# Latent attention with experts on one core: probability transfers issued from two queues, inverted sums stored in one piece

## The chip, the core and the metric

The kernel runs on one core of a Trainium2 chip. The metric is the time of one execution in device microseconds (us). TensorE (PE) multiplies, VectorE (DVE), ScalarE (ACT) and GpSimd (POOL) compute, and SyncE (SP) does nothing but wait and issue DMAs. Each engine runs its own instruction list in order; semaphores order the engines among each other.

## What is computed

Eight batches of 512 rows by 256 go through an attention layer with a low-rank latent, a layer norm, a layer of experts and a second layer norm. The change is in the attention:

```python
q = (x @ wq_a_w + wq_a_b) @ wq_b_w + wq_b_b          # 16 heads, 128 + 64 columns each
ckv = x @ wkv_a_w + wkv_a_b                           # latent of 64 columns, and 64 rotated ones
scores = jnp.einsum('bqhd,bkhd->bhqk', qf, kf) / math.sqrt(V_HD)
probs = jax.nn.softmax(scores.astype(jnp.float32), axis=-1).astype(qf.dtype)
out = jnp.einsum('bhqk,bkhd->bqhd', probs, v)
out = out.reshape(bs, seq_len, N_HEADS * V_HD)
return out @ wo_w + wo_b
```

## The kernel before

The attention works on **pairs** of heads, 8 pairs in each of 8 batches, so 64 steps of a software pipeline. All five engines walk the same list of steps (`walk`), and in step n they work on six pairs at once: S = n (scores), Q = n+1 (its query is made), R = n-1 (its probabilities are regrouped), T = n-2 (values), U = n-3 (scaling, split into a high and a low part), O = n-4 (output projection). A step has four blocks k = 0 to 3; block k is two tiles of 128 queries against 512 keys. k = 0, 1 belong to the first head of the pair, k = 2, 3 to the second.

- PE: scores of block k (`s_bank`, six matmuls; two PSUM buffers, so block k waits until ACT has read block k-2, semaphore `exp_done`). Behind block 0 come the projection of O and one product of the next query, behind blocks 1 and 2 another such product and a fourth of the values of T each (`values_of`, which waits for T's regrouped probabilities, semaphore `pt_set`), behind block 3 the other half of the values. The scores of the next step's block 0 wait for `q_lo_set[0]`.
- DVE: in each block first the row maxima (`neg_max`). In k = 0 then `scaled(U)` (divides the values' result by the row sums, `u_raw`), the query's `rot`, the 32x32 transposes of R's last block (`turn_block(R, 3)`, which raises `turned[3]`), and `inverse(R)` (reciprocal of the sums, transposed into `inv_t`). In k = 1 to 3 the query's `roped` and `turn_block(S, k-1)`, each of which waits for ACT's exponentials.
- ACT: exponentials of block k (two instructions, `probs`), which wait for the row maxima and for `turned` of two blocks earlier. Behind block 0 `u_high(U)`, behind block 2 the query's evacuation and `q_hi` of the first head, behind block 3 `q_hi` of the second.
- POOL: `q_lo` for each head, behind ACT's `q_hi`, and `u_lo`.
- SP: `regroup(S)` moves the transposed probabilities of a pair from `turn_b` to `probs_t` (both lie in the tensor `arena`) with 16 DMAs of 32 partitions by 4 KB, then takes the inverted sums through DRAM (`inv_scratch`) into `inv_b`, spread over 64 partitions for each head.

`turned[3]` of a pair comes in the step after its scores, and its values are wanted from the second block of the step after that. Some steps carry more. The step of pair 6 makes the next batch's latents (two waits of PE on ACT and DVE), pair 7 makes the next keys and values, and pair 3 of the next batch takes in the finished output (`residual`, `all_stats`). The experts follow behind the last pair; the change doesn't touch them.

Of the kernel before, what the change touches and what calls it, by code (L numbers as in the profile page):

```python
# [22 lines left out]
F32 = mybir.dt.float32  # L23
F32R = mybir.dt.float32r
ALU = mybir.AluOpType
# [3 lines left out]
P = 128  # L29
# [18 lines left out]
def program(nc, t, out):  # L48
    ctx = ExitStack()
    with ctx:  # L50
# [7 lines left out]
            return [sem(f"{name}{i}") for i in range(n)]  # L58

        x1_dram = nc.dram_tensor("x1_scratch", (BATCH, P, TT * DIM), F32, kind="Internal").ap()  # L60
        inv_dram = nc.dram_tensor("inv_scratch", (2, TILES, P), F32, kind="Internal").ap()


        s_bank = [ctx.enter_context(nc.psum_tensor(f"s_bank{i}", [P, 2, SEQ], F32)) for i in range(2)]
# [236 lines left out]
        @block.sync  # L301
        def _(sp):

            for dst, src, loaded in ((wqn, t["wqn"], m_loaded), (wkn, t["wkn"], m_loaded), (b_qn[:], t["b_qn"], m_loaded),
                          (wq_raw, t["wq_raw"], q_loaded), (b_q[:], t["b_q"], q_loaded),
                          (w_a[:], t["w_a"], k_loaded), (x_t[:], t["xT"][:, :, 0:SEQ], xt_loaded),
                          (b_a[:], t["b_a"], k_loaded), (rope[:], t["rope"], k_loaded),
                          (ident[:], t["ident"], k_loaded),
                          (wv, t["wv"], g_loaded), (wo, t["wo"], g_loaded), (b_v[:], t["b_v"], g_loaded),
                          (b_o[:], t["b_o"].to_broadcast([P, DIM]), g_loaded),  # L310
                          (x_b[:], t["x"][0], x_loaded)):
                sp.dma_start(dst, src).then_inc(loaded, 16)

            for dst, src in ((w_g[:], t["w_g"]), (b_g[:], t["b_g"].to_broadcast([P, EXPERTS])),
                             (b_pre[:], t["b_pre"]), (b_up[:], t["b_up"]), (b_down[:], t["b_down"]),
                             (before[:], t["before"].to_broadcast([P, EXPERTS * EXPERTS]))):
                sp.dma_start(dst, src).then_inc(small_loaded, 16)

            def regroup(S):

                sp.wait_ge(turned[3], S.n2)
                sp.wait_ge(pv, S.n2)
                for pi in range(4):
                    for g in range(4):
                        sp.dma_start(probs_t[32 * g:32 * g + 32, S.buf, pi * 1024:(pi + 1) * 1024],  # L325
                                     turn_b[32 * pi:32 * pi + 32, S.buf, g * 1024:(g + 1) * 1024])\
                            .then_inc(pt_set[S.buf], 16)

                sp.wait_ge(u_raw_set, S.n2)
                sp.wait_ge(inv_turned, S.n2)  # L330
                for pi in range(4):
                    sp.dma_start(inv_dram[S.buf, :, 32 * pi:32 * pi + 32], inv_t[32 * pi:32 * pi + TILES])\
                        .then_inc(inv_stored, 16)
                sp.wait_ge(inv_stored, S.count("stored", S.b * 512 + 64 * S.pair + 64))
                for h in range(2):
                    row = inv_dram[S.buf, TT * h:TT * h + TT].rearrange("(a c) q -> a (c q)", a=1)
                    sp.dma_start(inv_b[64 * h:64 * h + 64, S.buf], row.to_broadcast([64, SEQ]))\
                        .then_inc(inv_loaded[S.buf], 16)

            for p in range(4):  # L340
                regroup(Item(sp, 0, p))

            def x1_out(b, made):
                sp.wait_ge(x1_set, made)
                sp.dma_start(x1_dram[b], z[:].rearrange("p t d -> p (t d)")).then_inc(x1_stored, 16)

            with sp.Fori(0, BATCH - 1) as b:

                nb, made = sp.snap(b + 1), sp.snap(b + 2)
                sp.wait_ge(proj[1], nb)  # L350
                sp.dma_start(x_t[:], t["xT"][:, :, bass.ds(nb * SEQ, SEQ)]).then_inc(xt_loaded, 16)
                for p in range(4, PAIRS):
                    regroup(Item(sp, b, p))
                for p in range(4):
                    regroup(Item(sp, nb, p))
                sp.wait_ge(z_set, made)
                sp.dma_start(x_b[:], t["x"][nb]).then_inc(x_loaded, 16)
                x1_out(b, made)
            last = BATCH - 1

            sp.wait_ge(proj[1], BATCH)
            sp.wait_ge(x1_stored, 32)
            sp.dma_start(y_tok.rearrange("p t d -> p (t d)"), x1_dram[0]).then_inc(y_loaded, 16)
            for p in range(4, PAIRS - 1):
                regroup(Item(sp, last, p))

            sp.wait_ge(pt_set[0], 1024 * BATCH)
            sp.dma_start(raw_sh, t["w_sh"]).then_inc(fw_loaded, 16)
            sp.dma_start(raw_in, t["w_in"]).then_inc(fw_loaded, 16)
            regroup(Item(sp, last, PAIRS - 1))  # L370

            sp.dma_start(raw_out, t["w_out"]).then_inc(fw_late_loaded, 16)
            sp.wait_ge(pt_set[1], 1024 * BATCH)
            sp.dma_start(sel_raw, t["sel"]).then_inc(fw_late_loaded, 16)
            sp.wait_ge(z_set, BATCH + 1)
            sp.dma_start(y_res[:].rearrange("p t d -> p (t d)"), x1_dram[0]).then_inc(y_res_loaded, 16)
            x1_out(last, BATCH + 1)
            sp.wait_ge(x1_stored, 16 * BATCH + 16)

            def ff_batch(b, ahead, more):  # L380
                if ahead:

                    sp.wait_ge(y_turned, sp.snap(b + 2))
                    sp.dma_start(y_tok.rearrange("p t d -> p (t d)"), x1_dram[b + 2]).then_inc(y_loaded, 16)
                if more:

                    sp.wait_ge(z2_set[TT - 1], sp.snap(b + 2))
                    sp.dma_start(y_res[:].rearrange("p t d -> p (t d)"), x1_dram[b + 1]).then_inc(y_res_loaded, 16)
                sp.wait_ge(x1_set, sp.snap(b + BATCH + 2))
                sp.dma_start(out[b], z[:]).then_inc(stored, 16)  # L390

            sp.wait_ge(y_turned, 1)
            sp.dma_start(y_tok.rearrange("p t d -> p (t d)"), x1_dram[1]).then_inc(y_loaded, 16)
            with sp.Fori(0, BATCH - 2) as b:
                ff_batch(b, True, True)
            ff_batch(BATCH - 2, False, True)
            ff_batch(BATCH - 1, False, False)
            sp.wait_ge(stored, 16 * BATCH + 16)
# [3 lines left out]
        def _(pe):  # L402
# [55 lines left out]
            def values_of(T, kt):  # L458
                if kt == 0:

                    pe.wait_ge(pt_set[T.buf], T.moved)
                    if T.pair == 0:
                        pe.wait_ge(v_set, T.b1)

                    pe.wait_ge(u_raw_set, T.after(3))
                for h in range(2):
                    rhs = probs_t[:, T.buf].rearrange("p (i h t k c) -> p h k t i c", i=4, h=2, t=TT, k=TT)[:, h, kt]
                    mm = pe.matmul(u_bank[64 * h:64 * h + 64, :], v_lat[:, kt], rhs, start=(kt == 0), stop=(kt == TT - 1))  # L468
                if kt == TT - 1:
                    mm.then_inc(pv, 1)  # L470
# [232 lines left out]
        def _(act):  # L703
# [39 lines left out]
            def u_high(U):  # L743
                act.wait_ge(u_raw_set, U.after(4))
                act.wait_ge(o_done, U.n1)
                act.copy(u_hi[:, U.buf], u_raw[:]).then_inc(u_hi_set, 1)  # L746

            def g_high(r):
                act.wait_ge(g_made, r + 1)
                act.copy(g_hi[:, 4 * r:4 * r + 4, :], z_bank[:].rearrange("p k (a n) -> p (k a) n", a=2))\  # L750
                   .then_inc(g_hi_set, 1)

            def step(S, Q, R, T, U, O, latents=None, values=None):
                if T is not None and T.pair == 0:
                    values_in(T)
                for k in range(BLOCKS):
# [8 lines left out]
                    if k == 0:  # L765
                        if U is not None:
                            u_high(U)
                    if k == 1 and values is not None:

                        act.wait_ge(scores[1], S.n1)  # L770
                        key_high(values, 0)
# [25 lines left out]
            items = walk(act, step)  # L797

            u_high(items[5])
            act.wait_ge(fw_loaded, 16 * 2)  # L800
            act.copy(w_sh[:, 0:n_sh], raw_sh).then_inc(fw_hi_set, 1)
            act.copy(wq_split[:].rearrange(flat)[:, 0:n_in], raw_in).then_inc(fw_hi_set, 1)
# [70 lines left out]
        def _(dve):  # L873
# [65 lines left out]
            def inverse(S, first=False):  # L939
                dve.reciprocal(inv[:, 0:TILES], sums[:, S.buf]).then_inc(inv_set, 1)  # L940
                dve.wait_ge(inv_set, S.n1)
                if not first:
                    dve.wait_ge(inv_stored, S.count("stored", S.b * 512 + 64 * S.pair))
                dve.transpose(inv_t[:], inv[:]).then_inc(inv_turned, 1)

            def scaled(U):
                dve.wait_ge(pv, U.after(4))
                dve.wait_ge(inv_loaded[U.buf], U.spread)
                dve.wait_ge(u_lo_set, U.n1)
                dve.tensor_tensor(u_raw[:], u_bank[:], inv_b[:, U.buf], ALU.mult).then_inc(u_raw_set, 1)  # L950

            def g_low(r):
                dve.wait_ge(g_hi_set, r + 1)
# [381 lines left out]
```

## Time and profile before

| | |
|---|---|
| runs | 1403.27, 1409.04 and 1409.36 us, median 1409.04 |
| the profiled execution | 1408.36 us, its span 1406.6 us |
| PE busy | 1225.7 us (87%) |
| DVE busy | 1021.6 us (73%) |
| ACT busy | 689.7 us (49%) |
| POOL busy | 695.3 us (49%) |
| DMAs of probabilities | 1024, the first issued at 56.9, the last at 1067.5 us |

Some 1.8 us of the profiled execution lie outside of its span. Issuing a DMA isn't counted as busy. All 64 steps lie between about 40 and 1,085 us of the span; the rest is the load of the weights and the experts.

### The profile page before, as it was taken

The page shows a single profiled execution, that of the slowest core. Times are in us where ns is not written, and L with a number is a line of the kernel's source. Part 1 is how long each engine was busy: PE and PEld are TensorE (multiplying, and loading weights), DVE is VectorE, ACT ScalarE, POOL GpSimd, SP SyncE. Part 2 cuts the span into 40 slices and gives each one's busy share as a digit, 9 for nine tenths or more (in the row PEclk, how much of TensorE's full clock was granted, in tenths as well). Part 3 has the DMA queues.
Part 4 walks back from the last instruction along what each step waited for, and adds up shares of the span by engine and source line. Part 5 has one row for each costly group of instructions (what it writes and reads, how often), then busy time and mean ns, then how long its engine had stood idle before and what let it go on. Part 6 is the DMA issues. An engine that isn't in the chain of part 4 may idle for free.

```text
span 1406.6 us, 19146 instructions
## 1 busy us (share of the span) xinstructions
PE 1225.7 (87%) x5680; PEld 802.2 (57%) x5680; DVE 1021.6 (73%) x1382; ACT 689.7 (49%) x1582; POOL 695.3 (49%) x534
## 2 busy tenths in 40 slices
PE   5898999798889888988998899799975699999996
PEld 4644555455545545554554555355543588888885
DVE  2786878698768868886887788598853466666664
ACT  2554554455445545553554555455532345444542
POOL 1345456455645655564555556454731434444454
PEclk8999999999989999999999999899987899999998
DMA  6267466667756675675767576657665101111100
GB/s 236 60 161 184 114 165 158 163 162 167 179 133 157 163 198 130 161 181 136 171 148 196 120 176 156 180 131 179 175 159 168 60 16 45 45 45 45 45 31 31
DMA packets 77710, 187.38 MB, mean 133 GB/s; under 512 B 24680, under 2 KB 29168, under 8 KB 77040
## 3 DMA queue, kind: packets, MB, share of 16 engines
q1 hardware_dynamic: 77680, 187.02, 53.1%
q8 instruction: 14, 0.23, 0.1%
q14 instruction: 16, 0.13, 0.0%
HBM read 44.06 MB, written 8.65 MB: 37 GB/s over the span
## 4 chain that ended last, share of the span: by engine, by line
PE 32%; SPq 20%; DVE 16%; issue 16%; POOL 6%; DMA 5%; ACT 5%; POOLq 0%; DVEq 0%; ACTq 0%
SPq L325 16%; DVE arena L936 5%; PE s_bank L606 3%; PE s_bank L608 3%; PE s_bank L607 3%; DVE neg_max L981 3%; PE s_bank L504 3%; PE q_bank L420 3%; POOL q_lo L1202 2%; POOL roped L1207 2%; DMA inv_scratch<-inv_t 2%; PE s_bank L506 2%; PE s_bank L505 2%; DVE roped L927 2%; DVE rot L921 2%
## 5 line engine op out<-in xcount | busy, mean ns | idle before, releaser
L762 ACT ACTIVATE arena<-s_bank,neg_max 128x512 f32<-128x512 f32 x512 | 348.0, 686 | 343.5 <-DVE neg_max L981 343.3
L981 DVE TENSOR_REDUCE neg_max<-s_bank 128x2 f32<-128x1024 f32 x256 | 308.5, 1205 | 147.1 <-PE s_bank L506 146.0
L936 DVE STREAM_TRANSPOSE arena<-arena 128x1024 f32<-128x1024 f32 x256 | 315.4, 1232 | 0.0
L1202 POOL TENSOR_TENSOR q_lo<-roped,q_hi 128x512 fp32r<-128x512 f32 x128 | 163.9, 1281 | 303.2 <-ACT q_hi L728 303.2
L468 PE MATMUL u_bank<-arena,v_lat 128*64 128x512 f32 x1024 | 269.1, 627 | 27.4 <-DMA arena<-arena 27.4
L504 PE MATMUL s_bank<-k_hi,q_hi 128*128 128x512 f32 x512 | 235.8, 461 | 60.2 <-POOL q_lo L1202 60.2
L504 PEld LDWEIGHTS s_bank<-k_hi,q_hi 128*128 128x128 f32 x512 | 100.1, 196 | 224.9 <-issue 123.4
L505 PE MATMUL s_bank<-k_lo,q_hi 128*128 128x512 f32 x512 | 208.5, 407 | 0.0
L506 PE MATMUL s_bank<-k_hi,q_lo 128*128 128x512 f32 x512 | 208.2, 407 | 0.0
L1241 POOL TENSOR_TENSOR u_lo<-arena,u_hi 128x512 fp32r<-128x512 f32 x64 | 90.5, 1413 | 165.8 <-ACT u_hi L828 165.0
L728 ACT CAST q_hi<-roped 128x512 fp32r<-128x512 f32 x128 | 79.5, 621 | 144.9 <-POOL roped L1213 144.7
L1207 POOL TENSOR_TENSOR roped<-roped,rot 64x512 f32<-64x512 f32 x64 | 82.0, 1281 | 124.3 <-DVE roped L927 124.3
L438 PE MATMUL q_bank<-cq,wq_split 128*128 128x512 f32 x384 | 127.3, 413 | 12.3 <-DVE rot L921 6.2
L468 PEld LDWEIGHTS u_bank<-arena,v_lat 128*64 128x64 f32 x1024 | 58.2, 139 | 137.7 <-issue 105.9
L1197 POOL TENSOR_TENSOR u_lo<-u_raw,u_hi 128x512 fp32r<-128x512 f32 x64 | 81.6, 1276 | 86.5 <-ACT u_hi L746 86.5
L506 PEld LDWEIGHTS s_bank<-k_hi,q_lo 128*128 128x128 f32 x512 | 100.5, 196 | 23.9
L505 PEld LDWEIGHTS s_bank<-k_lo,q_hi 128*128 128x128 f32 x512 | 100.7, 197 | 19.8 <-issue 4.9
L1138 DVE SCALAR_TENSOR_TENSOR arena<-arena 128x512 f32<-128x512 f32 x64 | 52.3, 818 | 72.5 <-ACT arena L841 61.4
L762 ACT ACTIVATION_READ_ACCUMULATOR arena<-s_bank,neg_max 128x1 f32 x512 | 101.6, 198 | 0.0
L1211 POOL TENSOR_TENSOR roped<-roped,rope 64x512 f32<-64x512 f32 x64 | 86.5, 1351 | 9.2
L838 ACT ACTIVATE arena<-s_bank,b_pre 128x512 f32<-128x512 f32 x64 | 44.1, 689 | 93.6 <-PE s_bank L608 93.4
L1213 POOL TENSOR_TENSOR roped<-roped,rot 64x512 f32<-64x512 f32 x64 | 84.5, 1321 | 5.0
(147 smaller groups left out, 2143.4 us busy)
## 6 DMA issues: line engine op xcount, KB each, us to landing
arena<-arena SPq DMA_DIRECT2D x1024, 128.0 KB, 2.4
inv_b<-inv_scratch SPq DMA_DIRECT2D x128, 128.0 KB, 2.9
x_t<-in_xT SPq DMA_DIRECT2D x8, 512.0 KB, 6.9
x_b<-in_x SPq DMA_DIRECT2D x8, 512.0 KB, 5.1
inv_scratch<-inv_t SPq DMA_DIRECT2D x256, 1.0 KB
x_scratch<-z SPq DMA_DIRECT2D x8, 512.0 KB, 5.6
x_t<-x_scratch SPq DMA_DIRECT2D x8, 512.0 KB, 3.8
x_b<-x_scratch SPq DMA_DIRECT2D x8, 512.0 KB, 3.3
```

The lines of the kernel that those rows point to most:

```text
L325: sp.dma_start(probs_t[32 * g:32 * g + 32, S.buf, pi * 1024:(pi + 1) * 1024], turn_b[32 * pi:32 * pi + 32, S.buf, g * 1024:(g + 1) * 1024])\
L438: mm = pe.matmul(q_bank[:], wq_split[:, Q.pair, s, c * P:(c + 1) * P], cq[:], start=(s == 0), stop=(s == 1))
L468: mm = pe.matmul(u_bank[64 * h:64 * h + 64, :], v_lat[:, kt], rhs, start=(kt == 0), stop=(kt == TT - 1))
L504: pe.matmul(dst, q_hi[:, S.buf, h, cols], k_hi[:, h], start=True, stop=False)
L505: pe.matmul(dst, q_hi[:, S.buf, h, cols], k_lo[:, h], start=False, stop=False)
L506: mm = pe.matmul(dst, q_lo[:, S.buf, h, cols], k_hi[:, h], start=False, stop=True)
L762: e = act.activation(probs[:, k % 2, m * SEQ:(m + 1) * SEQ], s_bank[k % 2][:, m], ACT.Exp, bias=neg_max[:, S.buf, j:j + 1], accum_out=sums ...
L936: dve.transpose(rows[:, k // 2, 8 * (k % 2):8 * (k % 2) + 8], probs[:, k % 2].rearrange("p (a g c) -> p a g c", a=8, g=4)).then_inc(turned ...
L981: dve.tensor_reduce(neg_max[:, S.buf, 2 * k:2 * k + 2], s_bank[k % 2][:], AX.X, ALU.max, negate=True).then_inc(rowmax[k], 1)
L1202: pool.tensor_tensor(q_lo[:, Q.buf, h], roped[:, h], q_hi[:, Q.buf, h].bitcast(F32), ALU.subtract)\
L1207: pool.tensor_tensor(roped[0:ROPE, 0], roped[0:ROPE, 0], rot[0:ROPE], ALU.add).then_inc(q_added[0], 1)
L1241: pool.tensor_tensor(h_lo[:, SLOT[u]], hidden[:, u % 2], h_hi[:, SLOT[u]].bitcast(F32), ALU.subtract)\
```

## The change

The 16 DMAs of a pair are split. SP issues those of the source's first 64 partitions, ACT those of the other 64, in a new `regroup` of its own that stands in block 0 behind `u_high` and waits for `turned[3]` and `pv`. On SP the inverted sums now leave ahead of its eight DMAs, in one DMA of 128 partitions by 32 columns in place of four of 8 by 32; the waits `inv_turned`, `pv` and `u_raw_set` stand accordingly. Since the stored block has another layout, the load into `inv_b` has 4 pieces of 128 columns to a row in place of one of 512, the columns of `u_bank` come in the order (block of 32-row groups, tile) in place of (tile, block), `values_of` reads its moving operand in that order, and `scaled` writes `u_raw` back in the old order. The number of matmuls and of VectorE instructions is the same. In the diff the first `regroup` is SP's, the second one ACT's.

```diff
-        inv_dram = nc.dram_tensor("inv_scratch", (2, TILES, P), F32, kind="Internal").ap()
+        inv_dram = nc.dram_tensor("inv_scratch", (2, P, 32), F32, kind="Internal").ap()
...
             def regroup(S):
 
-                sp.wait_ge(turned[3], S.n2)
+                sp.wait_ge(inv_turned, S.n2)
+                sp.dma_start(inv_dram[S.buf], inv_t[:]).then_inc(inv_stored, 16)
                 sp.wait_ge(pv, S.n2)
-                for pi in range(4):
+                sp.wait_ge(u_raw_set, S.n2)
+                for pi in range(2):
                     for g in range(4):
                         sp.dma_start(probs_t[32 * g:32 * g + 32, S.buf, pi * 1024:(pi + 1) * 1024],
                                      turn_b[32 * pi:32 * pi + 32, S.buf, g * 1024:(g + 1) * 1024])\
                             .then_inc(pt_set[S.buf], 16)
 
-                sp.wait_ge(u_raw_set, S.n2)
-                sp.wait_ge(inv_turned, S.n2)
-                for pi in range(4):
-                    sp.dma_start(inv_dram[S.buf, :, 32 * pi:32 * pi + 32], inv_t[32 * pi:32 * pi + TILES])\
-                        .then_inc(inv_stored, 16)
-                sp.wait_ge(inv_stored, S.count("stored", S.b * 512 + 64 * S.pair + 64))
+                sp.wait_ge(inv_stored, S.count("stored", S.b * 128 + 16 * S.pair + 16))
...
-                    rhs = probs_t[:, T.buf].rearrange("p (i h t k c) -> p h k t i c", i=4, h=2, t=TT, k=TT)[:, h, kt]
+                    rhs = probs_t[:, T.buf].rearrange("p (i h t k c) -> p h k i t c", i=4, h=2, t=TT, k=TT)[:, h, kt]
...
+            def regroup(S):
+
+                act.wait_ge(turned[3], S.n2)
+                act.wait_ge(pv, S.n2)
+                for pi in range(2, 4):
+                    for g in range(4):
+                        act.dma_start(probs_t[32 * g:32 * g + 32, S.buf, pi * 1024:(pi + 1) * 1024],
+                                      turn_b[32 * pi:32 * pi + 32, S.buf, g * 1024:(g + 1) * 1024])\
+                            .then_inc(pt_set[S.buf], 16)
...
                         if U is not None:
                             u_high(U)
+                        if R is not None:
+                            regroup(R)
...
-                    dve.wait_ge(inv_stored, S.count("stored", S.b * 512 + 64 * S.pair))
+                    dve.wait_ge(inv_stored, S.count("stored", S.b * 128 + 16 * S.pair))
...
-                dve.tensor_tensor(u_raw[:], u_bank[:], inv_b[:, U.buf], ALU.mult).then_inc(u_raw_set, 1)
+                by_group = "p (i t c) -> p i t c"
+                dve.tensor_tensor(u_raw[:].rearrange("p (t i c) -> p i t c", t=TT, i=4),
+                                  u_bank[:].rearrange(by_group, t=TT, i=4),
+                                  inv_b[:, U.buf].rearrange(by_group, t=TT, i=4), ALU.mult).then_inc(u_raw_set, 1)
```

The order of ACT's instructions in a regular step, from `u_high` to the second head's `q_hi`, with what each waits for. Before:

```order
L746 CAST u_hi<-u_raw 128x512 [waits o_done,u_raw_set]
L762 ACTIVATE arena,sums<-s_bank,neg_max 128x512 [waits turned3,rowmax1]
L762 ACTIVATE arena,sums<-s_bank,neg_max 128x512
L762 ACTIVATE arena,sums<-s_bank,neg_max 128x512 [waits turned0,rowmax2]
L762 ACTIVATE arena,sums<-s_bank,neg_max 128x512
L724 ACTIVATE roped<-q_bank,b_q 128x512 [waits q_lo_set1,qproj1]
L728 CAST q_hi<-roped 128x512 [waits q_added0]
```

And with the change:

```order
L744 CAST u_hi<-u_raw 128x512 [waits o_done,u_raw_set]
L752 DMA arena<-arena 32x1024 [waits pv,turned3]
L752 DMA arena<-arena 32x1024 x7
L770 ACTIVATE arena,sums<-s_bank,neg_max 128x512 [waits turned3,rowmax1]
L770 ACTIVATE arena,sums<-s_bank,neg_max 128x512
L770 ACTIVATE arena,sums<-s_bank,neg_max 128x512 [waits turned0,rowmax2]
L770 ACTIVATE arena,sums<-s_bank,neg_max 128x512
L722 ACTIVATE roped<-q_bank,b_q 128x512 [waits q_lo_set1,qproj1]
L726 CAST q_hi<-roped 128x512 [waits q_added0]
```

Eight DMA issues now stand between `u_hi` and the exponentials of block 1, with everything of blocks 1 and 2 behind them.

On SP one pair's work before:

```order
L325 DMA arena<-arena 32x1024 [waits pv,turned3]
L325 DMA arena<-arena 32x1024 x15
L332 DMA inv_scratch<-inv_t 8x32 [waits inv_turned,u_raw_set]
L332 DMA inv_scratch<-inv_t 8x32 x3
L337 DMA inv_b<-inv_scratch 64x512 [waits inv_stored]
L337 DMA inv_b<-inv_scratch 64x512
```

And with the change:

```order
L322 DMA inv_scratch<-inv_t 128x32 [waits inv_turned]
L327 DMA arena<-arena 32x1024 [waits u_raw_set,pv]
L327 DMA arena<-arena 32x1024 x7
L334 DMA inv_b<-inv_scratch 64x4x128 [waits inv_stored]
L334 DMA inv_b<-inv_scratch 64x4x128
```

SP's list is 11 issues long in place of 22, and the store of the inverted sums leads it.

## Rows read from the trace of the kernel before

**Rows 1.** Page: the chain that ended last, share of the span by engine.
```profile
PE 32%; SPq 20%; DVE 16%; issue 16%; POOL 6%; DMA 5%; ACT 5%; POOLq 0%; DVEq 0%; ACTq 0%
```

**Rows 2.** Issues by line: duration in ns, min/median/max, first and last start.
```profile
L325 SPq DMA_DIRECT2D arena<-arena x1024: 513/591/1863, 56.9 to 1067.5; - x171
...
L337 SPq DMA_DIRECT2D inv_b<-inv_scratch x128: 482/489/792, 69.7 to 1073.3; - x128
```

**Rows 3.** Timeline of SP's queue in a regular step: start, us, instruction.
```profile
323.39 1.12 SPq L337 DMA_DIRECT2D inv_b<-inv_scratch  x2
324.68 10.06 SPq L325 DMA_DIRECT2D arena<-arena  x16
```

**Rows 4.** Timeline of VectorE, the same step: block 0, turned[3], block 2, next block 0.
```profile
320.61 1.23 DVE L981 TENSOR_REDUCE neg_max<-s_bank 128x2 f32<-128x1024 f32 x1 [2.13 <-PE s_bank L506]
...
323.18 1.23 DVE L936 STREAM_TRANSPOSE arena<-arena 128x1024 f32<-128x1024 f32 x1
...
327.68 1.18 DVE L981 TENSOR_REDUCE neg_max<-s_bank 128x2 f32<-128x1024 f32 x1
...
334.53 1.23 DVE L981 TENSOR_REDUCE neg_max<-s_bank 128x2 f32<-128x1024 f32 x1 [2.13 <-PE s_bank L506]
```

**Rows 5.** Timeline of ScalarE, the same step: u_hi, exponentials of blocks 1 and 2.
```profile
323.87 0.61 ACT L746 CAST u_hi<-u_raw 128x512 fp32r<-128x512 f32 x1
325.98 0.69 ACT L762 ACTIVATE arena<-s_bank,neg_max 128x512 f32<-128x512 f32 x1 [1.50 <-DVE neg_max L981]
...
328.89 0.69 ACT L762 ACTIVATE arena<-s_bank,neg_max 128x512 f32<-128x512 f32 x1 [1.47 <-DVE neg_max L981]
```

**Rows 6.** Timeline of GpSimd, the same step: q_lo of the first head.
```profile
331.51 1.27 POOL L1202 TENSOR_TENSOR q_lo<-roped,q_hi 128x512 fp32r<-128x512 f32 x1 [3.55 <-ACT q_hi L728]
```

**Rows 7.** Timeline of TensorE, the same step.
```profile
324.24 1.08 PE L468 MATMUL u_bank<-arena,v_lat 128*64 128x512 f32 x4
...
326.74 0.65 PE L438 MATMUL q_bank<-cq,wq_split 128*128 128x512 f32 x2
...
328.33 0.50 PE L504 MATMUL s_bank<-k_hi,q_hi 128*128 128x512 f32 x1
...
329.92 1.94 PE L468 MATMUL u_bank<-arena,v_lat 128*64 128x512 f32 x8
332.83 0.50 PE L504 MATMUL s_bank<-k_hi,q_hi 128*128 128x512 f32 x1 [0.98 <-POOL q_lo L1202]
```

**Rows 8.** TensorE behind an idle time of 2.6 us in another batch.
```profile
514.53 1.48 PE L468 MATMUL u_bank<-arena,v_lat 128*64 128x512 f32 x4 [2.60 <-DMA arena<-arena]
...
518.59 0.63 PE L438 MATMUL q_bank<-cq,wq_split 128*128 128x512 f32 x2
```

**Rows 9.** Stretches: length, busy by engine (instructions), granted TensorE clock, DMA share, GB/s.
```profile
514.50:518.60 4.10, 4.07 (x11) 2.34 (x12) 3.03 (x4) 1.45 (x4) 1.28 (x1) 0.58 0.58 157
324.20:326.80 2.60, 2.60 (x12) 1.39 (x12) 2.48 (x6) 1.10 (x4) 1.39 (x2) 1.00 0.57 178
```

**Rows 10.** The step of pair 6: SP, VectorE, TensorE and ScalarE.
```profile
244.99 10.66 SPq L325 DMA_DIRECT2D arena<-arena  x16
...
254.76 1.23 DVE L936 STREAM_TRANSPOSE arena<-arena 128x1024 f32<-128x1024 f32 x1
...
258.93 0.21 DVE L944 STREAM_TRANSPOSE inv_t<-inv 128x32 f32<-128x32 f32 x1 [2.86 <-DMA inv_scratch<-inv_t]
...
259.09 1.98 PE L468 MATMUL u_bank<-arena,v_lat 128*64 128x512 f32 x4 [3.20 <-DMA arena<-arena]
...
264.64 0.69 ACT L762 ACTIVATE arena<-s_bank,neg_max 128x512 f32<-128x512 f32 x1 [2.91 <-DVE neg_max L981]
```

**Rows 11.** The step of pair 3 with the residual: turned[3], block 2's exponentials.
```profile
337.08 1.23 DVE L936 STREAM_TRANSPOSE arena<-arena 128x1024 f32<-128x1024 f32 x1
...
343.93 0.69 ACT L762 ACTIVATE arena<-s_bank,neg_max 128x512 f32<-128x512 f32 x1 [2.60 <-DVE neg_max L981]
```

**Rows 12.** DMA queue between 325 and 334 us: packets, MB, share of 16 engines.
```profile
q1 hardware_dynamic: 749, 1.93, 89.2%
```

More of the change, by code:

```diff
@@ L327, in regroup @@
                             .then_inc(pt_set[S.buf], 16)
-                sp.wait_ge(u_raw_set, S.n2)
-                sp.wait_ge(inv_turned, S.n2)
-                for pi in range(4):
-                    sp.dma_start(inv_dram[S.buf, :, 32 * pi:32 * pi + 32], inv_t[32 * pi:32 * pi + TILES])\
-                        .then_inc(inv_stored, 16)
-                sp.wait_ge(inv_stored, S.count("stored", S.b * 512 + 64 * S.pair + 64))
+                sp.wait_ge(inv_stored, S.count("stored", S.b * 128 + 16 * S.pair + 16))
                 for h in range(2):
-                    row = inv_dram[S.buf, TT * h:TT * h + TT].rearrange("(a c) q -> a (c q)", a=1)
-                    sp.dma_start(inv_b[64 * h:64 * h + 64, S.buf], row.to_broadcast([64, SEQ]))\
+                    rows = inv_dram[S.buf].rearrange("(i c) q -> i (c q)", i=4)[:, h * P:h * P + P]
+                    sp.dma_start(inv_b[64 * h:64 * h + 64, S.buf].rearrange("p (i c) -> p i c", i=4),
+                                 rows.rearrange("(a i) c -> a i c", a=1).to_broadcast([64, 4, P]))\
                         .then_inc(inv_loaded[S.buf], 16)
@@ L799, in _ @@
             u_high(items[5])
+            regroup(items[7])
             act.wait_ge(fw_loaded, 16 * 2)
```

## The prediction

> **What bounds the kernel now.** I read the page's chain of work first. It names SP's queue for 20% of the span, more than any engine but PE [rows 1], which invites the thought that SP's issuing is what the attention waits for. The timelines of one regular step say otherwise. SP issues 16 DMAs in 10.06 us, 0.63 us from one to the next (591 ns each and a gap) [rows 2, 3]. It is done with the pair before at 323.39 + 1.12 = 324.51, and the transposes that it must wait for (`turned[3]`) end at 323.18 + 1.23 = 324.41 [rows 3, 4]. So SP keeps up to within a tenth of a microsecond: it is full, but hardly late.
>
> A second loop is just as long, and it is the one to follow. It begins at block 0's row maxima (320.61), reaches `turned[3]` at 324.41 and block 2's row maxima at 327.68 + 1.18 [rows 4]. Then ACT's exponentials of block 2 start at 328.89, and behind them stand the query's evacuation and `q_hi` [rows 5]. POOL begins `q_lo` at 331.51 and takes 1.27 [rows 6]. PE starts the next step's scores at 332.83, having waited 0.98 us for just that [rows 7], and the next row maxima follow at 334.53, a period of 13.92 us [rows 4]. Every microsecond by which block 2's exponentials start later lengthens the step by one. ACT is idle for 1.50 us ahead of block 1 and for 1.47 us ahead of block 2 [rows 5]; that is all the slack it has here.
>
> SP is late only after the batch's own transfers. In the step of pair 6 its 16 DMAs start at 244.99, PE stands 3.20 us for them and VectorE 2.86 us for the stored sums of the pair before [rows 10].
>
> **The change part by part.**
>
> *SP's half.* SP has one store, eight DMAs and two loads: with 0.5 us for the store (the nearest row, a load of 64 rows, has 489 ns [rows 2]) 0.5 + 8 x 0.63 + 1.12 = 6.7 us of a step of 14. The store is on its way while the eight are issued, so VectorE no longer waits for it. SP stops being full. That alone gains nothing in a regular step, since the second loop is as long.
>
> *ACT's half, which decides.* ACT's queue issues in order, so everything of blocks 1 and 2 stands behind its eight issues. No DMA issued by ACT is in this trace. The nearest rows are SP's: 0.63 us for this very transfer; the least that any of these 1024 took is 0.51, and the loads' row has 0.49 [rows 2]. I take 0.63, since shape, source and destination are the same, so 8 x 0.63 = 5.0 us. The wait for `turned[3]` itself costs nothing, as block 1's exponentials need row maxima which VectorE makes behind it. `u_hi` ends at 324.48 [rows 5], so the issues run from 324.5 to 329.5. Block 1's exponentials start there (now 325.98) and take 2 x 0.69 [rows 5]; block 2's start at 330.9 in place of 328.89. The loop is longer by 2.0 us. `q_lo` is ready at 330.9 + (331.51 - 328.89) + 1.27 = 334.8, and the scores could start at once, 2.0 us later than at 332.83.
>
> *The cover on PE.* Block 3's scores need block 1's exponentials out of the buffer. They start at 328.33 now [rows 7] and would wait until about 330.9, so PE idles 2.6 us. Where PE idled 2.60 us in the trace, the granted clock fell: in the 4.1 us behind it it was 0.58 (half speed, 1.2 GHz, for most of it), against 1.00 in the regular stretch [rows 8, 9]. The same work, two value products' records and a block of scores, took 518.59 - 514.53 = 4.06 us there and 326.74 - 324.24 = 2.50 in the regular step [rows 7, 8], a loss of 1.56. From block 3's scores to the end of the values PE needs 331.86 - 328.33 = 3.5 us [rows 7], so it is free at 334.4 without the loss, ahead of `q_lo`, and at 336.0 with all of it. The step is thus longer by 2.0 to 3.2 us. I take 2.7, nearer to the upper, as the idle time has the length of the one seen and some of the slow time may fall where PE waits anyhow.
>
> *The other steps.* Of 64 steps, 63 have a pair to regroup. In seven (pair 3, with the residual) block 2's exponentials now start at 343.93; by the same count they would at 338.31 + 0.1 + 5.0 + 1.4 = 344.8 [rows 11], so +0.9. In seven (pair 6) the transposes end at 255.99; block 2's exponentials could start at 262.5 in place of 264.64 [rows 10], as PE and VectorE no longer stand for SP: -2.1. The other 49 count as regular, those with keys and values, too.
>
> *What I cost at nothing.* The transfers: in 9 us of issuing the queue's packets took 89.2% of the DMA engines' time [rows 12], so 16 DMAs fill the engines for about 9 us, and from two queues they are no sooner through than that. They are wanted in the next step, some 14 us behind `turned[3]`, so this is hidden; were it more than 14, each microsecond would be on the path. The value products read 32-element runs before and after; the order of runs has no price in any row, and I take none, with PE's 0.98 us of idle time per step as cover. `scaled` writes in runs of 32, as VectorE's transposes do, 1024 elements in 1.23 us [rows 4], so 0.6 us for 512, which is no more than such an operation takes now; it lies ahead of `turned[3]`, on the path, and a tenth would cost 64 x 0.1 = 6 us. The loads in four pieces have most of two steps to land.
>
> *The sum.* 49 x 2.7 + 7 x 0.9 - 7 x 2.1 = 132.3 + 6.3 - 14.7 = +124 us. The profiled execution had 1408.36, 0.7 below the median of 1409.04: 1408.4 + 124 = 1532 us.
>
> The Trainium skill (DMA: Bandwidth & Descriptors, Issuing engines are not separate DMA queues) says that starting DMAs on several engines saves only the sequencer's time, which is usually small beside the DMA. Here it isn't small: 10.06 of 13.92 us [rows 3, 4]. By that sentence the change moves nothing that counts and the time stays; by the rows it moves 5 us onto a queue that has 1.5.
>
> **The rivals.**
>
> *The two queues get in each other's way.* SP and ACT begin within half a microsecond of each other, and what of the 591 ns is the queue's own and what is shared can't be seen where only one issues. If the issues take turns, ACT's eight last as long as SP's sixteen do now, 10.1 us, 5.0 more in each of 63 steps: 1532 + 317 = 1849. If the DMA engines hold them back to the 9 us of above, ACT's eight last up to 9.0: 1532 + 63 x 4.0 = 1784. For it speaks the share of 89.2%, against it that one issue differs little from the next in the trace (513 least, 591 median). The Trainium skill (Perfetto Trace Analysis, DMA Instruction — HWDGE) describes a descriptor generator that is locked for exclusive use while it is in use, and shared by two sequencers; that is this rival.
>
> *Other side: ACT issues cheaply.* Block 2's exponentials start 328.89 - 324.41 = 4.48 us behind `turned[3]` now. With c for one issue they start at 0.1 + 8c + 1.4, so up to c = 0.37 us nothing is lost, and the step of pair 6 gives back its 3.0 us (between VectorE's 2.86 and PE's 3.20 [rows 10]): 1408.4 - 7 x 3.0 = 1387. The turning point lies where 49 steps lose what seven gain, at c of about 0.42. Against it stands that no issue of this transfer was under 0.51 [rows 2], but those are SP's.
>
> *The change does little.* With c between 0.38 and 0.42, or with issues that overlap ACT's arithmetic, loss and gain cancel: 1402 to 1416.
>
> **How the numbers follow.** The forecast's case has 0.65, the queues in each other's way 0.17, the cheap issue 0.12, cancelling 0.06. The forecast's own range: 49 steps at 2.0 give 1408.4 + 98 - 8 = 1498, at 3.2 1557; an issue of 0.55 takes off 63 x 8 x 0.08 = 40, one of 0.70 adds 35, so 1470 to 1590. To hold 8 in 10 the range goes down to the cheap issue, 1380, and up to a mild form of the first rival, 1650 (two more microseconds a step); the full form is left out. A difference of 0.5% (7 us) is about what a measurement here can tell. Faster by more: 0.12; within: 0.06; slower: 0.82.
>
> **What the profile after would show.** ACT's queue: eight issues a step of about 0.63 us, between `u_hi` and block 1's exponentials. SP: 11 issues and long waits for VectorE. Regular period 16 to 17 us; PE idle 2.6 us ahead of block 3's scores, with a granted clock well under 1.0 behind it. No wait of PE for `arena` and none of VectorE for `inv_scratch` in the step of pair 6. ACT's issues at 1 us or more would be the first rival; a period of 13.9 the second. Wrong altogether would be a longer `u_raw`, or slower value products, which no row excludes.

## The result, and the profile after

The changed kernel takes 1599.45 us in the median (1598.15 to 1600.39, 4 runs), the kernel before 1406.15 us in the same job (1400.15 to 1409.36). The ratio is 1.1364, 95% interval 1.1328 to 1.14: 13.6% slower. Forecast were 1532 us, and 1380 to 1650 as the range. The direction and the mechanism hold; the loss is 193 us where the sum gave 124, and the time lies above the range that the forecast's own case gave itself (1470 to 1590).

The page after: busy time by engine, then the chain that ended last, by engine and by line.

```profile
PE 1308.5 (82%) x5680; PEld 834.1 (52%) x5680; DVE 1039.1 (65%) x1382; ACT 690.8 (43%) x1582; POOL 690.5 (43%) x534
...
PE 44%; ACTq 18%; DVE 12%; issue 12%; ACT 8%; POOL 5%; DMA 1%; POOLq 0%; DVEq 0%; SPq 0%
ACTq L752 17%; PE u_bank L466 8%; PE s_bank L502 5%; ACT arena L770 5%; DVE arena L947 4%; PE s_bank L504 4%; PE s_bank L503 4%; PE s_bank L604 3%; PE s_bank L606 3%; PE s_bank L605 3%; PE q_bank L418 3%; DVE neg_max L995 2%; DVE rot L932 2%; PE q_bank L436 1%; PE z_bank L479 1%
```

SP's queue is gone from the chain (20% in [rows 1], now 0%) and ACT's queue stands there with 18%. ACT's arithmetic is what it was, 690.8 us; PE is busy for 83 us more with the same 5680 matmuls, at a mean granted clock of 0.895 in place of 0.954. The issues by line, duration in ns as min/median/max:

```profile
L752 ACTq DMA_DIRECT2D arena<-arena x512: 513/618/1459, 57.0 to 1261.3; - x171
```
```profile
L327 SPq DMA_DIRECT2D arena<-arena x512: 534/625/1694, 57.8 to 1262.3; - x171
```

An issue on ACT's queue costs about what it costs on SP's, and both a little more than SP's did alone (591 in [rows 2]). One regular step after, first VectorE from block 0 over `turned[3]` to the next block 0, which answers to [rows 4]:

```profile
361.01 1.22 DVE L995 TENSOR_REDUCE neg_max<-s_bank 128x2 f32<-128x1024 f32 x1 [2.57 <-PE s_bank L504]
...
363.56 1.23 DVE L947 STREAM_TRANSPOSE arena<-arena 128x1024 f32<-128x1024 f32 x1
...
371.83 1.25 DVE L947 STREAM_TRANSPOSE arena<-arena 128x1024 f32<-128x1024 f32 x1 [2.60 <-ACT arena L770]
...
378.59 1.23 DVE L995 TENSOR_REDUCE neg_max<-s_bank 128x2 f32<-128x1024 f32 x1 [2.06 <-PE s_bank L504]
```

ScalarE, which answers to [rows 5]:

```profile
363.61 0.62 ACT L744 CAST u_hi<-u_raw 128x512 fp32r<-128x512 f32 x1
364.82 5.43 ACTq L752 DMA_DIRECT2D arena<-arena  x8
370.35 0.69 ACT L770 ACTIVATE arena<-s_bank,neg_max 128x512 f32<-128x512 f32 x1 [6.13 <-issue]
...
371.70 0.69 ACT L770 ACTIVATE arena<-s_bank,neg_max 128x512 f32<-128x512 f32 x1
...
373.59 0.64 ACT L726 CAST q_hi<-roped 128x512 fp32r<-128x512 f32 x1
```

And GpSimd and TensorE, which answer to [rows 6] and [rows 7]:

```profile
374.31 1.26 POOL L1216 TENSOR_TENSOR q_lo<-roped,q_hi 128x512 fp32r<-128x512 f32 x1 [5.97 <-ACT q_hi L726]
```
```profile
371.86 0.50 PE L502 MATMUL s_bank<-k_hi,q_hi 128*128 128x512 f32 x1 [3.08 <-ACT arena L770]
...
374.05 2.92 PE L466 MATMUL u_bank<-arena,v_lat 128*64 128x512 f32 x8
376.90 0.49 PE L502 MATMUL s_bank<-k_hi,q_hi 128*128 128x512 f32 x1
```

The transposes end at 364.79. Eight issues run from 364.82 to 370.25, 0.68 us each, and only then come the exponentials of block 1 (5.6 us behind `turned[3]`; 1.6 before) and block 2 (6.9; 4.48 before). PE stands for 3.08 us ahead of block 3's scores. Then it needs 5.04 us to the end of the value products where it took 3.53, and goes into the next scores without a wait, at 376.90, though `q_lo` was ready at 375.57. So PE at a low clock ends the step, not `q_lo`. The step is longer by 3.08 us of waiting and 1.51 us of slow work, less the 0.98 us for which PE used to wait for `q_lo`, 3.6 in all. The granted clock behind that wait, in this step and in the one before it (length, busy by engine, granted clock, DMA share, GB/s; 0.67 is a mean over a stretch partly at 1.2 and partly at 2.4 GHz, 0.52 is the lower level nearly throughout):

```profile
371.80:376.90 5.10, 5.04 (x15) 2.09 (x15) 3.62 (x3) 3.88 (x11) 2.45 (x2) 0.67 0.70 161
353.10:359.30 6.20, 6.20 (x14) 2.60 (x14) 3.60 (x3) 3.82 (x10) 3.53 (x3) 0.52 0.59 131
```

In the 42 steps of six batches that are not pair 6's, PE waits for about 3.2 us here. Its work behind it is slow each time: by 1.2 to 1.5 us in 30 of them, by 2.3 to 2.8 us in the other 12, among them all six of pair 0.

The step of pair 6 was to become shorter, and PE does not wait for `arena` any more, nor VectorE for `inv_scratch`. But PE now waits longer for ACT's evacuation in that step, 22.5 us more in seven of them. Before and after (us in all, times, longest):

```profile
PE q_bank L420 <- ACT roped L724: 13.0, 7, 2.7
```
```profile
PE q_bank L418 <- ACT roped L722: 35.5, 7, 5.2
```

The lengths of the steps, from one block 0's row maxima to the next, as means over six batches (worked out from the starts of those instructions), by the pair whose scores are made:

| kernel | 0 | 1 | 2 | 3 | 4 | 5 | 6 | 7 | batch |
|---|---|---|---|---|---|---|---|---|---|
| before | 13.7 | 13.9 | 13.9 | 16.1 | 14.3 | 13.9 | 26.7 | 15.0 | 127.6 |
| changed | 18.7 | 17.6 | 17.6 | 17.9 | 18.5 | 17.6 | 26.5 | 19.0 | 153.6 |
| none on ACT | 13.7 | 13.9 | 13.9 | 15.7 | 14.5 | 13.8 | 26.0 | 14.8 | 126.4 |
| the split alone | 18.3 | 18.1 | 18.0 | 18.0 | 18.6 | 17.9 | 27.0 | 18.8 | 154.7 |
| two on ACT | 13.7 | 13.9 | 13.9 | 15.8 | 14.5 | 13.8 | 25.3 | 14.9 | 125.7 |
| four on ACT | 13.7 | 13.9 | 13.9 | 15.4 | 14.6 | 13.8 | 23.3 | 14.9 | 123.5 |
| six on ACT | 16.1 | 15.2 | 14.9 | 15.4 | 15.2 | 15.3 | 25.2 | 16.4 | 133.7 |
| eight, in two places | 13.8 | 13.9 | 13.9 | 15.5 | 14.5 | 17.5 | 25.4 | 14.9 | 129.4 |
| eight, SP's later | 17.5 | 17.2 | 17.6 | 17.2 | 17.2 | 17.3 | 26.1 | 17.5 | 147.4 |
| eight, PE's wait filled | 17.0 | 18.1 | 17.2 | 17.4 | 16.7 | 17.0 | 28.9 | 17.9 | 150.1 |

From the first pair's block 0 to the last pair's the changed kernel needs 1201.0 us, the kernel before 999.1: 202 us more. Behind the last pair's block 0 it is 9 us shorter (360.5 against 369.8), which leaves 192 us between the two profiled executions.

### The profile page after: what moved, and what is told of

It reads as the page before. It is cut to its first block, busy times and chain, and to the rows that moved or that the text cites. A ratio compares the mean times of both kernels' runs of the same rounds, so it can differ in the third digit from the quotient of the medians.

```text
span 1598.6 us, 18954 instructions
## 1 busy us (share of the span) xinstructions
PE 1308.5 (82%) x5680; PEld 834.1 (52%) x5680; DVE 1039.1 (65%) x1382; ACT 690.8 (43%) x1582; POOL 690.5 (43%) x534
## 3 DMA queue, kind: packets, MB, share of 16 engines
q10 hardware_dynamic: 24576, 67.14, 16.7%
## 4 chain that ended last, share of the span: by engine, by line
PE 44%; ACTq 18%; DVE 12%; issue 12%; ACT 8%; POOL 5%; DMA 1%; POOLq 0%; DVEq 0%; SPq 0%
ACTq L752 17%; PE u_bank L466 8%; PE s_bank L502 5%; ACT arena L770 5%; DVE arena L947 4%; PE s_bank L504 4%; PE s_bank L503 4%; PE s_bank L604 3%; PE s_bank L606 3%; PE s_bank L605 3%; PE q_bank L418 3%; DVE neg_max L995 2%; DVE rot L932 2%; PE q_bank L436 1%; PE z_bank L479 1%
## 5 line engine op out<-in xcount | busy, mean ns | idle before, releaser
L502 PE MATMUL s_bank<-k_hi,q_hi 128*128 128x512 f32 x512 | 252.4, 493 | 184.2 <-ACT arena L770 177.4
L466 PE MATMUL u_bank<-arena,v_lat 128*64 128x512 f32 x1024 | 311.3, 717 | 0.9 <-DVE u_raw L962 0.9
L502 PEld LDWEIGHTS s_bank<-k_hi,q_hi 128*128 128x128 f32 x512 | 107.3, 209 | 354.4 <-ACT arena L770 226.6
L504 PE MATMUL s_bank<-k_hi,q_lo 128*128 128x512 f32 x512 | 226.8, 443 | 0.0
L503 PE MATMUL s_bank<-k_lo,q_hi 128*128 128x512 f32 x512 | 224.8, 439 | 0.0
L466 PEld LDWEIGHTS u_bank<-arena,v_lat 128*64 128x64 f32 x1024 | 68.8, 163 | 151.5 <-issue 151.3
L504 PEld LDWEIGHTS s_bank<-k_hi,q_lo 128*128 128x128 f32 x512 | 110.4, 216 | 27.2
L503 PEld LDWEIGHTS s_bank<-k_lo,q_hi 128*128 128x128 f32 x512 | 109.8, 215 | 21.9 <-issue 5.3
L418 PE MATMUL q_bank<-x_t,w_a 128*128 128x512 f32 x60 | 44.1, 875 | 52.9 <-ACT roped L722 35.5
L1225 POOL TENSOR_TENSOR roped<-roped,rope 64x512 f32<-64x512 f32 x64 | 81.6, 1275 | 9.2
```

The costliest lines, as they stand in the source:

```text
L418: mm = pe.matmul(dst[:], w_a[:, d, c], x_t[:, d], start=(d == 0), stop=(d == DC - 1))
L502: pe.matmul(dst, q_hi[:, S.buf, h, cols], k_hi[:, h], start=True, stop=False)
L503: pe.matmul(dst, q_hi[:, S.buf, h, cols], k_lo[:, h], start=False, stop=False)
L504: mm = pe.matmul(dst, q_lo[:, S.buf, h, cols], k_hi[:, h], start=False, stop=True)
```

## The experiments

The theory: everything behind ACT's eight issues starts late, and the loop through block 2's exponentials and PE carries that into every step. Rivals: the loss is in the new store, loads or order; it goes with the number of issues or with two queues at once, wherever they stand.

**Take the split away, keep the rest.** SP issues all 16, ACT none:

```diff
-                for pi in range(2):
+                for pi in range(4):
...
-                        if R is not None:
-                            regroup(R)
```

> The changed kernel with all 16 DMAs of a pair back on SP and none on ACT; the store in one piece ahead of them, the loads in four pieces and the block order of the value products stay. If ACT's eight issues in front of block 1's exponentials are the whole loss, the regular step is back at 13.9 us, and the time at 1406 or below it: SP now needs 0.33 + 16 x 0.63 + 1.3 = 11.7 us a pair instead of 14.0, so the waits in the step of pair 6 should shrink, up to 7 x 3 = 21 us, 1385 to 1406. If the new order or the scaling in runs cost something, it stays with this kernel: some 1420 to 1450, with a longer regular step.

Measured: 1391.59 us against 1404.64, ratio 0.9922 (0.9894 to 0.995). The new store, the loads, the order of the value products and the scaling in runs together cost nothing: the regular step is 13.9 us. Together they gain 13 us. SP's list is 19 issues long in place of 22, and the store now lands while the 16 are issued: this wait of VectorE, here before (us in all, times, longest), is gone.

```profile
DVE inv_t L944 <- DMA inv_scratch<-inv_t: 29.1, 11, 5.0
```

About a third of what the profiled execution gains lies behind the last pair's block 0 (364.1 us in place of 369.8). Which of the four parts brings how much isn't separated. `u_raw` has the same duration in the kernel before and in the changed one:

```profile
L950 DVE TENSOR_TENSOR u_raw<-u_bank,inv_b 128x512 f32<-128x512 f32 x64 | 43.5, 680 | 0.0
```
```profile
L962 DVE TENSOR_TENSOR u_raw<-u_bank,inv_b 128x512 f32<-128x512 f32 x64 | 43.5, 680 | 0.5 <-PE u_bank L466 0.5
```

**The split alone, on the kernel before.** The diff is the ACT half of the change, and `for pi in range(2)` on SP.

> The kernel before with the split alone: eight DMAs on SP, eight on ACT behind u_high; the four small stores behind SP's eight, the loads in one piece and the old order stay. If ACT's issues are the loss: as the changed kernel, 1590 to 1605. If part of the loss is in the store, the loads or the order: clearly below, 1500 to 1570.

Measured: 1616.19 us, ratio 1.1501 (1.1462 to 1.154). The whole loss is in the split. It is 17 us above the changed kernel and so above the expected 1590 to 1605, because this kernel lacks the gain that the experiment before it showed (13 us there).

**Fewer on ACT.** The 16 DMAs are dealt so that ACT has the last n of them, at the same place in its queue:

```diff
-                for pi in range(2):
+                for pi in range(3):
...
-                for pi in range(2, 4):
+                for pi in range(3, 4):
```

> The changed kernel with four of the 16 DMAs on ACT (the source's last 32 partitions) and twelve on SP. If what counts is how late block 2's exponentials start, four issues of 0.68 us end 2.8 us behind turned[3], block 2's exponentials could start at 4.3 and have 4.48 us today, so nothing is lost: 1385 to 1406, regular step 13.9. If what counts is that two queues issue at once, or the loss is in proportion to the number of issues, half of it or more stays: 1490 to 1560.

> The changed kernel with two DMAs on ACT, at the same place, and fourteen on SP. Below the threshold number of issues the regular step is 13.9 us, and what is left to win is SP's lateness in the step of pair 6: between the kernels with none and with four on ACT (1392 and 1369), 1375 to 1385. If the four gained in another way than through SP's load, it equals one of the two.

> The changed kernel with six DMAs on ACT, at the same place, and ten on SP. Six issues of 0.65 us: block 2's exponentials start 0.1 + 3.9 + 1.4 = 5.4 us behind turned[3], where 4.48 us cost nothing. If the loop through block 2's exponentials sets the step and no loss is there below the threshold, 0.9 us in 49 to 56 steps over the kernel with four (1369): 1413 to 1425, more only if PE's clock falls. If the loss is in proportion to the number of issues: about half of 1599 - 1369, near 1484.

Measured: two on ACT 1385.72 us (ratio 0.9849, 0.9806 to 0.9893), four 1368.88 us (0.9744, 0.9716 to 0.9772), six 1442.97 us (1.0249, 1.0196 to 1.0301), eight 1599.45. None to four gains, six to eight loses: there is a threshold, as the loop has it, and no price in proportion to the number. In the regular step with four, ScalarE's timeline reads:

```profile
318.50 2.45 ACTq L752 DMA_DIRECT2D arena<-arena  x4
321.05 0.69 ACT L770 ACTIVATE arena<-s_bank,neg_max 128x512 f32<-128x512 f32 x1 [2.51 <-issue]
...
322.94 0.69 ACT L770 ACTIVATE arena<-s_bank,neg_max 128x512 f32<-128x512 f32 x1 [0.45 <-DVE neg_max L995]
```

Block 1's exponentials wait for the issues, but block 2's wait for VectorE again: 0.45 us is left of the 1.47 they had. What is gained is SP's lateness. The waits of PE for `arena`, before, with none on ACT and with four:

```profile
PE u_bank L468 <- DMA arena<-arena: 27.4, 11, 4.7
```
```profile
PE u_bank L466 <- DMA arena<-arena: 24.1, 10, 3.5
```
```profile
PE u_bank L466 <- DMA arena<-arena: 2.9, 7, 0.6
```

So this wait is 21 us shorter with four on ACT than with none, and the time is 23 us shorter.

With six the loss was 74 us over four, above the expected 44 to 56 (0.9 us a step): PE waits for ACT again, 96.5 us in all, and the steps of pairs 0 and 7 grow by 1.5 to 2.4 us. PE's wait is about 1.7 us in a step. In 31 of 42 steps its work behind it takes no longer than before, in 11 it takes 4.8 to 5.1 us for the 3.5 of before. So the slow time came behind waits of 1.7 us, too, in some steps.

**Eight on ACT, but not in one place.** Four stay behind `u_high`, four go behind block 3's exponentials (only the last pair's eight stay in one place):

```diff
-                            regroup(R)
+                            regroup(R, (2,))
...
                     if k == 3:
+                        if R is not None:
+                            regroup(R, (3,))
```

> The changed kernel with the same eight DMAs on ACT and eight on SP, but ACT's in two places: four behind u_high as in the change, four behind block 3's exponentials, where ACT waits for q_added of the second head for 2.7 us in the kernel with four. If the place counts and not the number, each part fits its gap: 1362 to 1385, regular step 13.9 to 14.1. If eight issues on ACT or two queues at once cost by themselves, most of the loss stays: 1500 and over. Between them: the last four land some 2 us later and PE may wait for arena in the next step, 1385 to 1430.

Measured: 1412.70 us, ratio 1.0031 (1.0002 to 1.0059). The same number of issues, on the same queues, with 187 of the 193 us gone. That settles the place against the number. The last case of the expectation is seen as well, in the step of pair 5. There ACT issues the late four (367.5 to 371.0) while SP issues the loads of the next batch (from 367.6), and PE waits for them:

```profile
377.40 1.23 PE L466 MATMUL u_bank<-arena,v_lat 128*64 128x512 f32 x4 [3.52 <-DMA arena<-arena]
```

That step has 17.5 us in place of 13.8. It is 3.7 of the 5.9 us by which a batch is longer than with four on ACT; another 2.1 are in the step of pair 6. That the loads delay the late four is read from these times alone.

**The two queues not at once.** SP's eight wait until ACT has done block 1's exponentials (except the last pair's):

```diff
                 sp.wait_ge(u_raw_set, S.n2)
+                if late:
+                    sp.wait_ge(exp_done[1], S.n2)
```

> The changed kernel with one wait more on SP: its eight DMAs of probabilities start when ACT has finished block 1's exponentials, so that the two queues no longer issue at once. If they slow each other, ACT's eight take 5.0 us instead of 5.4 to 5.7 and each step is 0.5 us shorter: 1565 to 1580, ACT's issues at 0.59 to 0.60 us median. If the queues don't touch each other: 1595 to 1605 and 0.62 as now.

Measured: 1555.96 us, ratio 1.1049 (1.1004 to 1.1093), 43 us less than the changed kernel and a little below the expected 1565 to 1580. In this step the eight issues take 5.21 us, with the median of one over all at 613 ns, not the 590 to 600 that I expected:

```profile
337.80 5.21 ACTq L754 DMA_DIRECT2D arena<-arena  x8
```

Over all 64 groups of eight on ACT the mean is 5.13 us (median 5.03), against 5.54 (5.51) in the changed kernel; SP's groups go from 5.88 to 5.08. So the queues do slow each other, by 0.4 us a step on ACT. PE's wait is accordingly 2.8 us in place of 3.2. That is some 26 of the 43 us. Most of the rest is PE's work behind the wait: it took more than 5.8 us in 12 of 42 steps of the changed kernel, and here in one. The steps of pairs 0, 4 and 7 are shorter by 1.2 to 1.6 us, the others by 0 to 0.7.

The edit moves SP's issues and the transfers that they start, so it doesn't tell whether an issue is slowed by the other queue's issues or by its transfers. Where ACT has four in one place, they take 2.45 us in the median, 0.61 each, although SP's begin during them; six take 4.06 (0.68 each) and eight 5.51 (0.69 each).

**Fill PE's wait.** The changed kernel, with the second half of the value products ahead of block 3's scores:

```diff
                             values_of(T, 1)
+                            values_of(T, 2)
+                            values_of(T, 3)
...
-                        if T is not None:
-                            values_of(T, 2)
-                            values_of(T, 3)
```

> The changed kernel, with the second half of the value products moved on PE from behind block 3's scores to ahead of them, into the idle time in which PE waits for block 1's exponentials. If 1.3 us and more of each step are PE's work behind that wait at a lower granted clock, PE now goes from block 3's scores straight to the next step's, and waits for q_lo there: 1.3 us a step less, 1500 to 1545, granted clock above 0.95. If ACT's lateness alone sets the period (PE's clock costs nothing), the time stays at 1590 to 1605.

Measured: 1567.79 us, ratio 1.1147 (1.1107 to 1.1187): 32 us less, of the 54 and more expected. The granted clock between the first and the last pair is 0.92 against 0.88 in the changed kernel, not above 0.95:

```profile
57.00:1240.00 1183.00, 920.71 (x3768) 556.55 (x3770) 805.57 (x955) 522.36 (x1307) 536.86 (x427) 0.92 0.56 141
```
```profile
57.00:1265.00 1208.00, 968.62 (x3742) 546.11 (x3738) 805.77 (x945) 521.81 (x1298) 535.24 (x425) 0.88 0.54 137
```

PE's idle time is only cut in two. In a regular step it waits ahead of block 3's scores and again, for `q_lo`, ahead of the next step's, and then come the next row maxima:

```profile
381.45 0.50 PE L502 MATMUL s_bank<-k_hi,q_hi 128*128 128x512 f32 x1 [1.47 <-ACT arena L769]
...
385.22 0.80 PE L502 MATMUL s_bank<-k_hi,q_hi 128*128 128x512 f32 x1 [2.12 <-POOL q_lo L1215]
...
388.19 1.23 DVE L994 TENSOR_REDUCE neg_max<-s_bank 128x2 f32<-128x1024 f32 x1 [2.67 <-PE s_bank L504]
```

So with the value products out of the way `q_lo` ends the step again. But the slow time has moved, not gone: it now falls on the next block 0's scores, which stand in the loop. The row maxima begin 2.97 us behind them here, where it was 1.69 (376.90 to 378.59) in the changed kernel; 14 of the 30 steps of pairs 0, 1, 2, 4 and 5 have such a delay, of 0.2 to 1.3 us. And the step of pair 6, where the value products stand ahead of the scores, too, is 2.4 us longer than in the changed kernel. That PE's work behind the wait is part of the period is shown by the 32 us; the clock's own share in them isn't separated by this run.

## Why the prediction was right in its mechanism and short in its size

*The second loop bounds the regular step, not SP.* Right. With SP's work cut from 22 issues to 19 (none on ACT), 17 or 15 (two and four on ACT, the store being one), the regular step stays at 13.9 us.

*Eight issues at 0.63 us on ACT.* The row of SP was a good stand-in for a lone queue: the median on ACT is 608 to 618 ns in every kernel, and eight take 5.03 us in the median with SP's held back. But beside SP's they took 5.54 us on average where the sum had 5.0. With SP's eight held back the loss is 147 us (1556 - 1409), and my sum with the whole of the clock's loss gives 49 x 3.2 + 6 - 15 = 148. That the two agree is partly luck: in that kernel the steps of pairs 1, 2 and 5 are longer by 3.3 to 3.7 us, not 3.2, the step of pair 6 is shorter by 0.7 us, not 2.1, and the part behind the last pair's block 0 is 5 us shorter, which I had not counted. The 43 us between this and the changed kernel are the first rival, in a mild form: I gave it 4 or 5 us a step, as an alternative, when it was 0 to 1.6 on top of the forecast's case. The runs show no full taking of turns: an issue takes 0.69 us on ACT and 0.73 us on SP with both queues busy, not twice 0.6. The Trainium skill (Perfetto Trace Analysis, DMA Instruction — HWDGE) has the generator locked for exclusive use; since both queues get an issue through in some 0.7 us, at most half of that can be spent under such a lock.

*The cover on PE.* The step that was mis-sized. I took 2.7 us from bounds of 2.0 and 3.2, on the thought that part of the slow time falls where PE waits anyhow. None does. PE is idle for 3.08 us, loses 1.51 us (5.04 against 3.53) and is then the last to be ready; measured are 3.75 us a regular step. The 0.5 us above my upper bound are mostly the longer issues, which made PE's wait 3.1 us and not 2.6. In the step of pair 0 shown above the slow work is longer still, 6.2 us from 353.10 on at a granted clock of 0.52. With 3.75 for 2.7 in 49 steps the sum grows by 51 us, to 1584.

*The other steps.* For the residual's I had +0.9, measured +1.8. For pair 6's I had -2.1, measured -0.2. The gain is there (the kernel with four shows -3.4 in that step), but ACT's lateness takes it back: PE's wait for the evacuation `roped` is 3.2 us longer. Pairs 0, 4 and 7, counted as regular, lose 4.0 to 5.0 us. Against this stand the 9 us behind the last pair's block 0, which the sum left out.

*What was costed at nothing.* Right for the scaling, the order and the loads (regular step 13.9 us with none on ACT). I missed a gain: the store in one piece ahead of the 16, with its loads and the order, is worth 13 us.

*The rivals.* The cheap issue is refuted by 618 ns. Its threshold, worked out as 0.37 us for each of eight, 3.0 us in all, fits: four issues (2.45 us) cost nothing, six (4.06 us) cost 74 us over four. So the threshold lies between 2.45 and 4.06 us.

*The forecast's own range.* Its lower end should have been 1498 - 40 = 1458, not 1470; nothing hangs on it. Its upper end, 1590, was too low for the same reason as the sum.

The best of the kernels has four DMAs on ACT and twelve on SP: 1368.88 us, 2.6% under the kernel before. The idea of the change is sound; its share was twice what ACT has room for.

## What to carry over

A DMA issue takes its queue's time like any instruction, here 0.6 us, and it is the engine's own queue on a computing engine. Before a transfer is moved there, measure the idle time just ahead of the next instruction behind it (here 1.5 us twice, 3.0 in all up to block 2) and move no more than fits, or split it over several gaps. Where it doesn't fit, look for the engine two steps down, here TensorE: it lost 3.1 us of waiting and then 1.5 us and more by its clock, and the second loss came on top of the first.

## What I had not expected

The clock's loss at TensorE lasts longer than the wait had led me to think: behind 3.1 us of idle time PE lost another 1.5 us in most steps and 2.7 us in some (6.2 us for the work of 3.5), with a granted clock of 0.67 and 0.52 over the two stretches. With six DMAs on ACT it came behind a wait of some 1.7 us in 11 of 42 steps. And the two queues, each with half of the transfers, slow each other: eight issues on ACT took 5.13 us on average with SP's held back and 5.54 us beside them. Some 26 of the 43 us between these two kernels are the issues' own time, most of the rest is the longer slow time of TensorE behind it. What slows the issues, the other queue's issues or its transfers, stays open.
